# A fused attention and filter kernel: order of TensorE's down rows, of SyncE's loads and of ScalarE's second pass

### Which function is being tuned?

```
x = x + L0(gn(x))        # x: (8, 512, 128, 128) float32; gn over groups of 16 channels
x = x + L1(gn(x))

L0: per head of 64 channels, S = 128*128 positions:
    A, Bm, V = Wa x + ba, Wb x + bb, Wv x + bv
    G = A @ softmax(Bm, over S)^T
    Z = G @ softmax(V, over the 64 channels)
L1: y = up by 2 with a separable filter of 12 taps (rows, then columns)
    y = clip(leaky_relu(y + bias) * sqrt(2), -256, 256)
    out = down by 2 with a separable filter of 12 taps (rows, then columns)
```

### Which lines change?

There are three parts. On TensorE, `down_rows` is split: its 32 float32 matmuls keep the name and now stand at the head of an odd step, ahead of `remainder_rows`, `up_columns` and `up_rows`; its 6 small matmuls with the remainder rows become `down_own`, which stands where the whole stood, behind `up_rows`, and signals the pair as complete. On SyncE, the load of `xh` for the next unit goes behind the three swaps of the first half of the images, and ahead of the first swap of the second half. On ScalarE, in the second pass, the spread of the maxima comes straight behind the exponential of an even block, ahead of the centring; and the cast of an odd block is made two blocks earlier, behind the exponential and the centring of an odd block.

```diff
--- before.py
+++ after.py
@@ -384,10 +384,6 @@
                         load_xc(u + 1, j + 2, s_xc[par])
                     if not after(1) and more:
                         load_copy(u + 1)
-                    if before(2):
-                        sp.wait_ge(s_st[par], 16 * (NBAT // 2 * u + j // 2))
-                        if more:
-                            load_xh(u + 1, j - 2, par)
                     if after(1):
                         sp.wait_ge(s_th, IMG * (g + 1) + HALF)
                         swap_rows(n, 1 - par, 0, 0)
@@ -395,6 +391,10 @@
                         sp.wait_ge(s_t1, IMG * (g + 1) + HALF)
                         swap_rows(n, 1 - par, 0, 1)
                         swap_rows(n, 1 - par, 0, 2)
+                    if before(2):
+                        sp.wait_ge(s_st[par], 16 * (NBAT // 2 * u + j // 2))
+                        if more:
+                            load_xh(u + 1, j - 2, par)
                     if after(1):
                         sp.wait_ge(s_th, IMG * (g + 2))
                         swap_rows(n, 1 - par, 1, 0)
@@ -664,15 +664,18 @@
 
                 def exp_v(k, r, before, after):
                     par = r % 2
-                    if after(2) and r % 2:
-                        act.wait_ge(s_vt, NBLK * u + k + 1)
-                        cast(k + 2, (r + 2) % RING)
                     act.wait_ge(s_v, NBLK * u + k + 1)
                     act.activation(ev_[par][:, :], v_ps[par], ACT.Exp, bias=bv_col[:, 0:1]).then_inc(s_e, 1)
+                    if par == 0:
+                        spread(k + 1)
+                    if k == 0:
+                        act.wait_ge(s_vt, NBLK * u + 2)
+                        cast(3, 3)
                     if after(RING):
                         centre(k + RING, r)
-                    if par == 0:
-                        spread(k + 1)
+                        if par:
+                            act.wait_ge(s_vt, NBLK * u + k + 3)
+                            cast(k + RING, r)
 
                 steps(act, NBLK, RING, exp_b, head=RING)
                 copy_t(NBLK * u + NBLK - 1)
@@ -1419,6 +1422,10 @@
                                 o = bank[t, (2 * r + c) * H:(2 * r + c + 1) * H]
                                 x = yb[:, (2 * p + r) % YRING, :, c * P + t.start:c * P + t.stop]
                                 mm(o[:, DB0:H], x[:, 1, :], dn_t[:], False, True, share=True)
+
+                def down_own(g, p, par):
+
+                    bank = dz_ps[p % 2]
                     pe.wait_ge(s_yrc, 3 * g + 2)
                     for c in range(2):
                         v = slice(c * P, (c + 1) * P)
@@ -1461,6 +1468,10 @@
                     g = NBAT * u + j
                     for i in range(IMG):
                         first = not before(1)
+                        if i % 2 and i > 1:
+                            down_rows(g, i // 2 - 1, par)
+                        elif i == 1 and before(1):
+                            down_rows(g - 1, PAIRS - 1, 1 - par)
                         if i == 1:
                             pe.wait_ge(s_o, 2 * (g - 1 if before(1) else g) + OCREDIT)
                             remainder_rows(g, par)
@@ -1480,9 +1491,9 @@
                         for _ in between:
                             pass
                         if i % 2 and i > 1:
-                            down_rows(g, i // 2 - 1, par)
+                            down_own(g, i // 2 - 1, par)
                         elif i == 1 and before(1):
-                            down_rows(g - 1, PAIRS - 1, 1 - par)
+                            down_own(g - 1, PAIRS - 1, 1 - par)
                         if before(1):
                             if i == 1:
                                 pe.wait_ge(s_yr, g + 1)
@@ -1517,6 +1528,7 @@
                 if more:
                     proj_b(u + 1, 1, 1)
                 down_rows(g, PAIRS - 1, 1)
+                down_own(g, PAIRS - 1, 1)
                 pe.wait_ge(s_y, IMG * (g + 1) + YCREDIT)
                 pe.wait_ge(s_z1, 4 * g + 3 + DCREDIT)
                 remainder_columns(g, 1, zr_ps)
```

### What does the profiler show before the change?

The page is one execution under the profiler, slowest core; times in us unless marked ns, Lnnn a source line. Parts: engine busy times, 40 slices in busy tenths (PEclk is TensorE's granted clock), DMA queues, the critical chain, the costliest instruction groups (busy, mean ns, idle before and its releaser), DMA issues.

```text
span 1805.1 us, 68129 instructions; the slowest of 8 cores (1791.4 to 1805.1 us)
## 1 busy us (share of the span) xinstructions
PE 1604.7 (89%) x28012; PEld 1194.4 (66%) x28012; DVE 1343.4 (74%) x3200; ACT 1425.0 (79%) x2981; POOL 1333.1 (74%) x2203
## 2 busy tenths in 40 slices
PE   0798889998999889999989888999999998899997
PEld 0454577877755557777775555887786555787886
DVE  6687877776687887678768788777767878677764
ACT  0678788887877878788878887888888787888885
POOL 3376688888665768788847676888885676888884
PEclk9999999999999999999999999999999999999998
DMA  8500025555510004555640001566553000233333
GB/s 270 139 2 2 26 68 142 149 150 139 141 48 2 2 25 105 142 133 153 157 134 14 2 3 37 133 154 154 141 153 89 2 2 3 48 90 75 85 87 78
DMA packets 250985, 156.99 MB, mean 87 GB/s; under 512 B 10932, under 2 KB 242356, under 8 KB 250676
## 3 DMA queue, kind: packets, MB, share of 16 engines
q1 hardware_dynamic: 249280, 152.22, 32.6%
q10 hardware_dynamic: 1396, 0.41, 0.1%
HBM read 71.71 MB, written 33.55 MB: 58 GB/s over the span
## 4 chain that ended last, share of the span: by engine, by line
PE 53%; ACT 19%; issue 9%; POOL 6%; DVE 6%; DMA 5%; SPq 3%; POOLq 0%; DVEq 0%; ACTq 0%
PE ps L1224 50%; ACT t L653 4%; DMA p<-t 4%; PE ps L1282 3%; ACT pt L694 3%; POOL t L538 3%; ACT yb L725 3%; SPq L322 2%; ACT t L698 2%; ACT xb L658 2%; ACT tspr L662 2%; ACT xn L702 1%; POOL t1r L544 1%; SPq L319 1%; POOL xn L525 1%
## 5 line engine op out<-in xcount | busy, mean ns | idle before, releaser
L725 ACT ACTIVATE yb<-ps,bias_b 128x532 f32<-128x532 f32 x512 | 361.2, 707 | 39.2 <-PE ps L1224 36.0
L538 POOL TENSOR_TENSOR t<-pt,t 128x266 f16<-128x266 f32 x480 | 326.7, 684 | 77.8 <-ACT t L698 77.1
L290 DVE TENSOR_SCALAR yb<-yb 128x532 f32<-128x532 f32 x512 | 272.3, 532 | 125.8 <-ACT yb L725 124.5
L1224 PEld LDWEIGHTS ps<-dn_t,yb 128*64 128x64 f32 x8192 | 263.0, 137 | 56.7 <-issue 54.1
L1224 PE MATMUL ps<-dn_t,yb 128*64 128x64 f32 (+1 forms) x8192 | 300.0, 226 | 0.4 <-issue 0.4
L1224 PE MATMUL ps<-up,xn 128*128 128x266 f16 x1536 | 257.2, 279 | 17.9 <-ACT t L698 6.1
L1224 PE MATMUL ps<-up_a,t 128*128 128x138 f16 x1920 | 255.3, 224 | 19.2 <-DMA p<-t 19.0
L491 POOL TENSOR_TENSOR xh<-xh,pt 128x512 f32<-128x512 f32 x124 | 205.3, 1657 | 84.2 <-DVE pt L957 84.2
L1224 PE MATMUL ps<-up_b,p 128*128 128x138 f16 x1920 | 255.6, 224 | 0.0
L476 POOL COPY xn<-xh 128x448 f32<-128x448 f32 x128 | 122.9, 960 | 134.6 <-PE ps L1224 84.0
L1112 DVE TENSOR_TENSOR z<-ps,z 128x512 f16<-128x512 f32 x256 | 175.6, 686 | 54.0 <-ACT z L707 49.3
(11 more groups left out here) (178 smaller groups left out, 3625.8 us busy)
## 6 DMA issues: line engine op xcount, KB each, us to landing
xc<-in_x SPq DMA_DIRECT2D x64, 512.0 KB, 5.0
xh<-in_x SPq DMA_DIRECT2D x60, 512.0 KB, 6.2
p<-t SPq DMA_DIRECT2D x240, 128.0 KB, 2.9
out<-xh SPq DMA_DIRECT2D x60, 512.0 KB, 3.8
t<-t SPq DMA_DIRECT2D x120, 128.0 KB, 2.6
xn<-in_x SPq DMA_DIRECT2D x8, 512.0 KB, 5.0
xh<-in_x SPq DMA_DIRECT2D x8, 256.0 KB, 3.2
out<-xh SPq DMA_DIRECT2D x8, 256.0 KB, 3.4
```

Of the source, the lines that this page charges most:

```text
L290: return nc.vector.tensor_scalar(v, v, CLAMP, -CLAMP, ALU.min, ALU.max)
L538: nc.gpsimd.tensor_tensor(t1[:, par, 1, i, :], t1w[i % 2], t1[:, par, 0, i, :], ALU.subtract).then_inc(s_t1, 1)
L725: act.activation(yb[:, i % YRING, :, :], y_ps[i % 2], ACT.Prelu, alpha=SLOPE, bias=bias_b[:, bass.ds(c0 + i, 1)]).then_inc(s_y, 1)
L1224: return nc.tensor.matmul(o, l, r, start=start, stop=stop, skip_group_check=share)
```

### How fast was the old version?

| | before |
|---|---|
| median of 3 runs | 1804.31 us (1803.57 to 1813.76) |
| the profiled execution | 1806.96 us |
| its span, slowest core | 1805.1 us |
| spans of the 8 cores | 1791.4 to 1805.1 us |
| PE (TensorE) busy | 1604.7 us, 89% |
| ACT (ScalarE) busy | 1425.0 us, 79% |
| DVE (VectorE) busy | 1343.4 us, 74% |
| POOL (GpSimd) busy | 1333.1 us, 74% |
| granted TensorE clock, mean by core | 0.988 to 0.995 |
| chain that ended last | PE 53%, ACT 19%, issue 9%, POOL 6%, DVE 6%, DMA 5%, SyncE's queue 3% |

### What did the forecast say?

The prediction took TensorE to bound the kernel in both changed stages (89% busy), its idle time being the stake. It summed 32 + 12 - 10 = 34 us less, 1770 us, with a range of 1746 to 1798 us.

### What happened to the run time?

The edit cost 0.67% of the run time.

| | before | after |
|---|---|---|
| median of 11 runs | 1804.31 us (1799.5 to 1813.8) | 1816.3 us (1813.5 to 1819.3) |
| ratio to before | | 1.0067, 95% interval 1.0053 to 1.0081 |
| span of the profiled execution, slowest core | 1805.1 us | 1815.8 us |
| PE busy | 1604.7 us, 89% | 1604.5 us, 88% |
| ACT busy | 1425.0 us, 79% | 1405.9 us, 77% |

The change made the kernel slower by 0.7%. Here and in the experiments, executions in which the cores of one die showed a lower TensorE clock, so that they took some per cent longer, are left out of the medians. A second pass runs here from the end of the product G (136.9 us and 1443.5 us before, 141.4 us and 1451.3 us after) to the statistics of the second norm (224.0 and 1531.6 us before, 219.8 and 1529.6 us after), and the last filter stage from there to the end. A batch is the distance from one block of remainder rows on TensorE to the next.

What follows compares the result with a forecast made beforehand.

Steps and rivals of the forecast that it cites:

- The second pass: Second pass: TensorE's waits for the spread maxima and bf16 cast nearly vanish, 0.5 us for each of 64 pairs, 32 us less.
- The loads behind the swaps: Filter stage: with the xh load behind the first half's swaps, most of the 19.0 us wait goes, 12 us less.
- TensorE's order: Filter stage: down rows cover the 29.1 us wait for kept rows, new waiting about eats this gain; 10 us more.
- strongest way to slower: Filter stage: bank's wait costs 1.5 us in each of 64 batches, second pass gives only 15 us; about 1835 us.

### Why was the prediction wrong?

**The main cause.** The prediction was 34 us faster, 1770 us, and the kernel became 12 us slower, because TensorE's new order in the filter stage costs 58.7 us: with that order alone put back the kernel took 1757.6 us instead of 1816.3. All `up_rows` go through one PSUM bank, and ScalarE has emptied it 1.5 to 1.6 us after they started. Before, the down rows of a pair stood between the `up_rows` of an odd step and of the following even step, and filled this time. Moved to the head of the odd step they leave only 1.0 us of work there, and TensorE waits 0.5 to 0.6 us in steps 4, 6 and 0 of every batch (a batch has eight steps, 0 to 7, one for each image). With only ScalarE's first pass over that bank left out, and TensorE's order as changed, the time fell by 44 us. The three parts of the change, put in one after the other, gave 34 us, gave 12.9 us and cost 58.7 us, which makes the 12 us.

**The second pass: the gain as forecast, in part by luck.** The prediction said that TensorE's waits for the spread maxima and for the bf16 cast would nearly vanish, 0.5 us for each of 64 pairs of blocks, 32 us in all, and that ScalarE would be the next limit near 4.8 us for a pair. With this part alone the kernel took 1770.5 us, 34 us less than before. The waits went, but the limit did not come: a pair takes 4.61 us instead of 5.40, 0.79 us less, and TensorE shows no idle time in it. That holds for some 13 of the 16 pairs of a unit. The pairs at the start and the end gain little or nothing, and the last step of a unit takes 0.9 us longer than before. So a unit fell by 8.7 to 9.8 us, 0.54 to 0.61 us for a pair on the mean: the pair was forecast too slow and the count too high, and the two about cancel.

**The loads behind the swaps: right.** 12 us less was forecast, and the distance between the two kernels that differ in this and not in TensorE's order is 12.9 us. The second half's swaps, which now follow the load, took little back: TensorE's wait for swaps was 8.5 to 14.6 us on the eight cores with the old order of loads and 0.7 to 2.3 us with the new one. The 19.0 us from which the forecast was read were those of one core; the other seven had 10.2 to 15.4 us. In the changed kernel the wait is 1.8 to 9.4 us; that more of it stays there with TensorE's new order was not followed up.

**TensorE's order: the mechanism right, the term mis-sized.** This is the step that failed: 10 us was put down for it, and it cost 58.7 us. The prediction named the wait, its place and its size in one batch (0.5 us in three of four pairs, and some at the output columns of step 4), and then said that this about eats the gain, 10 us more in all. The terms were never multiplied out. Three waits of 0.5 us are 1.5 us in a batch and 96 us in 64 batches, and against them stood the wait for the kept remainder rows, 29.1 us: by the prediction's own numbers 67 us more, not 10. The same slip is in its strongest way to slower, 1.5 us in each of 64 batches with only 15 us from the second pass, called 1835 us: with the 12 us of the loads the sum is 1804 + 96 - 15 - 12 = 1873 us.

Measured by distances of starts in the last filter stage, as means of its two kinds of batch and times 64: the three new waits at the bank are 1.73 us, 111 us in all; the one at step 2 is 0.17 us, 11 us; the output columns wait 0.10 us more, 6 us. Given back are the wait for the remainder rows, 0.79 us and so 51 us, where 29.1 us were recorded as idle time, and the old waits at the bank in steps 5 and 7, 0.39 us and so 25 us. That leaves 52 us. A batch grew by 0.81 us on the mean, 52 us in 64 batches, and the whole kernel by 58.7 us; where the other 7 us go was not looked into, but the waits for swaps, 4.5 us longer on the mean of the cores than with TensorE's order put back, are a part that fits.

**What the order was good for.** The cover for the remainder rows is real and worth having alone. With only the last pair of a batch moved to the head, the batches took 15.61 us against 15.91 with the old order, and the kernel 1742.3 us, the fastest of all that were run. At that place the down rows replace a wait; at the other three they leave one behind.

**The rivals.** That a pair's matmuls are split, 32 at the head of the step and 6 behind, does not cost by itself: with all of them at the head the kernel took 1892.2 us. There the waits for the bank grew by the 0.15 us of work that had been left between them, and a wait of some 0.64 us in a batch for GpSimd's low half of the remainder rows came up, 40.6 us in all. SyncE's order of loads is no loss either, as said above.

**Where a page and the trace meet.** The Trainium skill, page "PSUM — Partial Sum Buffer", section "PSUM bank collisions raise a hardware error", asks that PSUM be guarded by semaphores by bank and group of 32 partitions, or more simply by bank, and not by address, since an engine that reads a bank while TensorE writes to it can get wrong data. This kernel guards by bank, and the trace shows what that costs here: 139 recorded waits for ScalarE at the bank of `up_rows`, 57.2 us. The collision itself is not shown by any run. One more bank for `up_rows` would be the direct remedy, and was not tried: the kernel's code uses all eight banks in this stage.

### What carries over to other kernels?

When work moves from one side of a shared buffer's hold time to the other, write down for each use of the buffer what stands between it and the next, before and after, and multiply each shortfall by its count before netting anything. A filler is worth what it covers at its own place: here one of four moves of the down rows gained 0.3 us in a batch and the other three lost 1.2 us. Look at a wait's distance of starts and not only at its idle time, since overlapping records hid a part of each wait (0.38 us shown for 0.52 us lost at the bank, 0.54 for 0.70 at the remainder rows).

### What did the runs show of the hardware?

A wait can cost twice. In the kernel before, one wait of 2.92 us for a swap was followed by matmuls at half the clock. The view by windows, core 7: the stretch, its length, busy time of PE, PEld, DVE, ACT and POOL, then the granted clock, the DMA share and GB/s.

```profile
740.00:751.00 11.00, 10.91 (x229) 9.19 (x226) 9.76 (x19) 10.13 (x24) 9.89 (x19) 1.00 0.57 141
751.00:754.20 3.20, 0.36 (x10) 0.22 (x6) 1.51 (x3) 0.92 (x3) 2.60 (x7) 1.00 0.49 102
754.20:754.60 0.40, 0.32 (x6) 0.35 (x7) 0.00 (x0) 0.00 (x0) 0.33 (x1) 1.00 0.95 237
754.60:757.90 3.30, 3.30 (x23) 2.53 (x20) 1.56 (x4) 2.33 (x5) 0.69 (x1) 0.50 0.80 210
757.90:765.00 7.10, 7.03 (x156) 6.18 (x156) 3.93 (x8) 5.91 (x15) 4.70 (x9) 0.99 0.60 156
```

TensorE had been busy for 10.91 of 11 us, then was busy for 0.36 of 3.2 us; in the stretch in which it resumed the granted clock was still 1.00, and then it was 0.50 for 3.3 us, the lower of its two levels, 1.2 GHz. By an estimate from these rows, 1.65 us of work at the full clock took 3.3 us there, so the wait of 2.92 us cost some 4.6 us. The Trainium skill, page "TensorE: Matmul & The Clock Gate", section "HAM oscillation — how this bites in real kernels", tells of kernels in which a wait for DMA throttles TensorE, so that the work behind it starts at the low clock; this stretch agrees. The waits of 0.4 to 0.6 us that the new order brought had no such effect: in the last filter stage, with some nine of them in every 50 us, the mean granted clock of 200 us was 1.00.

```profile
1540.00:1740.00 200.00, 183.55 (x3577) 156.82 (x3577) 130.96 (x282) 163.95 (x388) 164.99 (x321) 1.00 0.31 74
```
